# Second cross attention batch by batch with fp32 scores on both row halves, and the local attention's tiles pipelined anew

### Which function is being tuned?

```python
x = x + L0_xattn(...)        # cross attention, 16 heads of 8, relative positions
x = x + L0_ffn(layernorm(x)) # fake-quantised gate/up/down

def _L1_xattn_ref(q, k, v, ...):          # q = layernorm(x), k = v = ctx; 8 batches of 128 x 128
    wq = (q @ wq_w.T + wq_b).reshape(b, t, H, DH)      # H, DH = 16, 8
    wk = (k @ wk_w.T + wk_b).reshape(b, t, H, DH)
    wv = (v @ wv_w.T + wv_b).reshape(b, t, H, DH)
    scores = jnp.einsum('bthd,bshd->bhts', wq, wk) / jnp.sqrt(jnp.float32(DH))
    probs = jax.nn.softmax(scores, axis=-1)
    attn = jnp.einsum('bhts,bshd->bthd', probs, wv)
    return attn.reshape(b, t, d) @ wo_w.T + wo_b

def _layer(x, ...):                        # L1_ffn: two of these, 8 heads of 64
    h = shift_token(x)
    q, k, v = jnp.split(h @ wqkv, 3, axis=-1)
    q = l2norm(q) * qs; k = l2norm(k) * ksc
    q, k = rotary_xpos(q, k)
    sim = einsum(q * 8, k) with a band mask of 64
    o = softmax(sim) @ v
    x = x + o @ wo
    x = x + gated_gelu(layernorm(shift_token(x)))
```

### What does the change do?

In the second cross attention a batch's scores for both groups of heads are fp32 products of 64 rows each, group 0 on rows 0 to 63 and group 1 on rows 64 to 127, issued in turn. Queries and keys are projected once (all 128 rows) and read from PSUM once. The bf16 splits and the bf16 masked blocks are gone; the keys are masked once, in fp32, by 8 VectorE operations ahead of the first feed-forward's residual. Units go batch by batch, and the division is by pairs of batches. In the local attention the maximum is subtracted by TensorE in PSUM (two bf16 products with the negated maximum rounded to bf16), exp reads PSUM, the rotation reads PSUM and is summed on VectorE ahead of the sum of squares, the weighing goes to banks 5 and 6, and the order of tile parts on TensorE, VectorE and ScalarE changes.

```diff
+        kblk = view(blkf, 4096, HG, NB, P)
         R = view(blkf, 0, 2, T)
-        UQ = view(blkf, 2048, 2, T)
...
-            for g in range(G):
-                project(w_x1, A_WK, ctxT, g, g)
-            pe.wait_ge(sem("proj"), 6)
+            project(w_x1, B_WK, ctxT, 0, 0)
+            pe.wait_ge(sem("proj"), 5)
...
-            def scores1(u):
-                g, n = u // NB, u % NB
-                if u == 0:
-                    pe.wait_ge(sem("proj"), 8)
+            def scores1(n):
                 if n == 0:
-                    pe.wait_ge(sem("st_set"), 4 + g)
-                if n % 4 == 0:
-                    pe.wait_ge(sem("blocks"), 1 + 2 * g + n // 4)
-                if u >= 2:
-                    pe.wait_ge(sem("less_max"), u - 1)
-                for st, b in ((stA, 0), (stA, 1), (stB, 2)):
-                    for c in range(2):
-                        i = add(ps[:, 2 * (u % 2) + c, :], st[:, g, P * n:P * (n + 1)],
-                                blk[:, b, 4 * c:4 * c + 4, n, :], start=(b == 0))
-                i.then_inc(sem("scores1"), 1)
+                    pe.wait_ge(sem("proj"), 6)
+                    pe.wait_ge(sem("key_blocks"), 1)
+                else:
+                    pe.wait_ge(sem("less_max"), 2 * n)
+                for c in range(2):
+                    for g in range(G):
+                        r = 64 * g
+                        i = mm(ps[:, 2 * g + c, :].rearrange("p (h k) -> p h k", h=4),
+                               full[r:r + 64, 2, P * n:P * (n + 1)], kblk[r:r + 64, 4 * c:4 * c + 4, n, :],
+                               start=True, stop=True)
+                        if c == 1:
+                            i.then_inc(sem("scores1"), 1)
...
-            U = G * NB
-            for u in range(U + 2):
-                if u < U:
-                    scores1(u)
-                if 1 <= u <= U:
-                    turn1(u - 1)
-                if u >= 2:
-                    weigh1(u - 2)
+            scores1(0)
+            for n in range(NB):
+                turn1(2 * n)
+                if n + 1 < NB:
+                    scores1(n + 1)
+                if n >= 1:
+                    weigh1(2 * n - 1)
+                turn1(2 * n + 1)
+                weigh1(2 * n)
+            weigh1(2 * NB - 1)
...
+                def shift(n):
+                    pe.wait_ge(sem("lmax"), b + n + 1)
+                    for c in range(2):
+                        i = add(ps[:, 3 + c, :], ident_b[:, :],
+                                lneg[:, n % 2, 4 * c:4 * c + 4].rearrange("p (h o) -> p h o", o=1).to_broadcast([P, 4, P]))
+                    i.then_inc(sem("lshifted"), 1)
...
                 for n in range(NB):
+                    shift(n)
                     if n + 2 < NB:
                         qkv(n + 2)
                     if n + 1 < NB:
                         turn_qk(n + 1)
                     if n >= 1:
                         turn_o(n - 1)
+                    turn_p(n)
                     if n >= 1:
                         project_o(n - 1)
-                    turn_p(n)
                     if n + 1 < NB:
                         score(n + 1)
                     weigh(n)
...
-            split_moving(full[:, 0, :])
...
+            dve.wait_ge(sem("proj"), 5)
+            for h in range(HG):
+                i = v.tensor_scalar(kblk[:, h, :, :], full[:, 0, :].rearrange("p (n t) -> p n t", n=NB),
+                                    const[:, C_ROWMASK + h:C_ROWMASK + h + 1], None, ALU.mult)
+                if h < HG - 1:
+                    step(i)
+                else:
+                    i.then_inc(sem("key_blocks"), 1)
...
-            set_blocks(0, 0, 24)
-            dve.wait_ge(sem("proj"), 7)
-            split_stationary(full[:, 2, :], stA[:, 0, :], stB[:, 0, :], T).then_inc(sem("st_set"), 1)
             take_values(1)
...
-                if u < 3:
-                    set_blocks(1, 8 * u, 8 * u + 8)
-                if u == 3:
-                    dve.wait_ge(sem("blocks"), 2)
-                    split_moving(full[:, 1, :])
-                if 4 <= u < 7:
-                    if u == 4:
-                        dve.wait_ge(sem("scores1"), 4)
-                    set_blocks(0, 8 * (u - 4), 8 * (u - 3))
-                if u == 5:
-                    dve.wait_ge(sem("proj"), 8)
-                    split_stationary(full[:, 3, :], stA[:, 1, :], stB[:, 1, :], T).then_inc(sem("st_set"), 1)
-                if 8 <= u < 11:
-                    if u == 8:
-                        dve.wait_ge(sem("scores1"), NB)
-                    set_blocks(1, 8 * (u - 8), 8 * (u - 7))
-                if u >= 6 and (u - 6) % 4 == 0:
-                    divide(1, (u - 6) // 8, (u - 6) // 4 % 2)
-            divide(1, 1, 1)
+                if u >= 6 and u % 4 == 2:
+                    divide_pair((u - 6) // 4)
+            divide_pair(3)
...
-                    step(v.tensor_reduce(ss[:, :], SQ.rearrange("p (h j) -> p h j", j=LD), AX.X, ALU.add))
-                    settle()
-                    v.tensor_scalar(ss[:, :], ss[:, :], 1e-24, None, ALU.max).then_inc(sem("ss"), 1)
-                    u = heads(UQ[:, n % 2, :])
+                    u = ps[:, 0:2, :].rearrange("p s (h j) -> p s h j", h=LH)
                     tab = tabs[:, l, :, :, :].rearrange("p c s (o j) -> p c s o j", o=1)
-                    dve.wait_ge(sem("qkv_read"), b + n + 1)
                     if l == 0 and n == 0:
                         dve.wait_ge(sem("tables"), 1)
                     if n >= 2:
                         dve.wait_ge(sem("qkT_ps"), b + n - 1)
                     step(v.tensor_tensor(heads(R[:, n % 2, :]), u, tab[:, 0].to_broadcast([P, 2, LH, LD]), ALU.mult))
-                    if b + n >= 1:
-                        dve.wait_ge(sem("rot_sum"), b + n)
                     t2 = heads(T2)
                     step(v.tensor_tensor(t2[:, :, :, 0:32], u[:, :, :, 32:64],
                                          tab[:, 1, :, :, 0:32].to_broadcast([P, 2, LH, 32]), ALU.mult))
                     v.tensor_tensor(t2[:, :, :, 32:64], u[:, :, :, 0:32],
                                     tab[:, 1, :, :, 32:64].to_broadcast([P, 2, LH, 32]), ALU.mult)\
                         .then_inc(sem("rotated"), 1)
+                    settle()
+                    dve.wait_ge(sem("rotated"), b + n + 1)
+                    step(v.tensor_tensor(R[:, n % 2, :], R[:, n % 2, :], T2, ALU.add))
+                    step(v.tensor_reduce(ss[:, :], SQ.rearrange("p (h j) -> p h j", j=LD), AX.X, ALU.add))
+                    settle()
+                    v.tensor_scalar(ss[:, :], ss[:, :], 1e-24, None, ALU.max).then_inc(sem("ss"), 1)
...
-                for n in range(NB):
-
-                    s = ps[:, 3:5, :].rearrange("p b (h k) -> p (b h) k", k=P)
-                    dve.wait_ge(sem("lscores"), b + n + 1)
-                    step(v.tensor_reduce(m1[:, n % 2, :], s, AX.X, ALU.max))
-                    settle()
-                    if n >= 2:
-                        dve.wait_ge(sem("pT_ps"), 2 * (b + n - 1))
-                    v.tensor_tensor(S1[:, n % 2, :].rearrange("p (h k) -> p h k", h=LH), s,
-                                    m1[:, n % 2, :].rearrange("p (h o) -> p h o", o=1).to_broadcast([P, LH, P]),
-                                    ALU.subtract).then_inc(sem("lless_max"), 1)
-                    if n + 2 < NB:
-                        rotate(n + 2)
-                    if n >= 1:
-                        add_output(n - 1)
...
+                for n in range(NB):
+
+                    s = ps[:, 3:5, :].rearrange("p b (h k) -> p (b h) k", k=P)
+                    dve.wait_ge(sem("lscores"), b + n + 1)
+                    if n >= 2:
+                        dve.wait_ge(sem("lshifted"), b + n - 1)
+                    v.tensor_reduce(lneg[:, n % 2, :], s, AX.X, ALU.max, negate=True).then_inc(sem("lmax"), 1)
+                    if n >= 1:
+                        divide_output(n - 1)
+                    if 2 <= n + 1 < NB:
+                        unit_norm(n + 1)
                     if n + 2 < NB:
-                        unit_norm(n + 2)
+                        rotate(n + 2)
+                    if n >= 1:
+                        add_output(n - 1)
+                divide_output(NB - 1)
...
-            take_projection(6, w_x1, 2, 0, A_BQK, stA[:, 0, :])
-            take_projection(7, w_x1, 3, 2, A_BQK + 1, stA[:, 1, :])
+            take_projection(5, w_x1, 2, 0, B_BQK)
...
                 for n in range(NB):
+                    act.wait_ge(sem("lshifted"), b + n + 1)
+                    if n >= 2:
+                        act.wait_ge(sem("pT_ps"), 2 * (b + n - 1))
+                    a(S1[:, n % 2, :], ps[:, 3:5, :].rearrange("p b k -> p (b k)"), ACT.Exp).then_inc(sem("lexp"), 1)
+                    if n + 2 < NB:
+                        square(n + 2)
                     if n + 1 < NB:
                         take_turned_qk(n + 1)
```

(131 more changed lines are left out.)

12 lines of the change are left out of this document (5 added, 7 removed).

### Where does the old version spend its time?

The page is one execution under the profiler, slowest core; times in us unless marked ns, Lnnn a source line. Parts: engine busy times, 40 slices in busy tenths (PEclk is TensorE's granted clock), DMA queues, the critical chain, the costliest instruction groups (busy, mean ns, idle before and its releaser), DMA issues.

```text
span 643.8 us, 10253 instructions
## 1 busy us (share of the span) xinstructions
PE 490.7 (76%) x4272; PEld 365.6 (57%) x4273; DVE 436.1 (68%) x826; ACT 224.2 (35%) x369; POOL 64.6 (10%) x34
## 2 busy tenths in 40 slices
PE   4389999999443778898767788766696787886757
PEld 2188999898212356677734555555253555655524
DVE  6989877952778889785257877662338667774243
ACT  2224333220431233335134433532344334542222
POOL 3300000000000400000011211110102111111020
PEclk9789999995755777789667988969596788986569
DMA  8100000010000000000000000000000000000000
GB/s 360 58 2 3 3 4 3 3 35 1 1 0 0 1 1 1 0 2 1 2 0 0 1 1 0 2 1 0 0 1 0 1 0 2 1 1 1 0 0 34
DMA packets 1485, 8.43 MB, mean 13 GB/s; under 512 B 160, under 2 KB 160, under 8 KB 1184
## 3 DMA queue, kind: packets, MB, share of 16 engines
q1 hardware_dynamic: 1440, 7.78, 3.1%
HBM read 7.26 MB, written 0.52 MB: 12 GB/s over the span
## 4 chain that ended last, share of the span: by engine, by line
PE 48%; DVE 34%; ACT 12%; issue 5%; DMA 1%; ACTq 0%; DVEq 0%
PE ps L231 11%; PE ps L483 7%; PE ps L328 5%; PE ps L577 4%; DVE blk L673 4%; PE ps L448 4%; PE ps L496 3%; PE ps L542 2%; DVE blk L915 2%; ACT PT L1158 2%; PE ps L435 2%; ACT blk L1123 2%; ACT blk L1120 2%; PE ps L584 2%; DVE stats L608 2%
## 5 line engine op out<-in xcount | busy, mean ns | idle before, releaser
L483 PE MATMUL ps<-w_f,full 128*128 128x512 f32 x96 | 61.4, 789 | 17.1 <-DVE blk L963 11.2
L1226 POOL TENSOR_TENSOR blk<-blk 128x1024 f32<-128x1024 f32 x16 | 37.5, 2343 | 213.5 <-DVE blk L921 213.5
L905 DVE TENSOR_REDUCE ss<-blk 128x16 f32<-128x1024 f32 x16 | 19.5, 1219 | 50.4 <-ACT blk L1120 50.4
L231 PE MATMUL ps<-blk,stA 128*128 128x64 bf16 (+1 forms) x576 | 49.7, 227 | 4.1 <-issue 4.1
L483 PEld LDWEIGHTS ps<-w_f,full 128*128 128x128 f32 x96 | 23.6, 264 | 45.4 <-issue 44.9
L1148 ACT ACTIVATE blk<-ps 128x512 f32<-128x512 f32 x16 | 9.6, 597 | 104.9 <-PE ps L496 104.9
L1046 ACT ACTIVATE St<-ps 128x512 f32<-128x512 f32 x32 | 19.1, 598 | 73.9 <-PE ps L231 73.9
L231 PEld LDWEIGHTS ps<-blk,stA 128*128 128x128 bf16 x576 | 34.8, 104 | 14.5 <-issue 8.4
L231 PE MATMUL ps<-blk,stB 128*128 128x64 bf16 (+1 forms) x288 | 39.7, 228 | 0.0
L328 PE MATMUL ps<-V,PT 128*64 128x9 f32 x512 | 37.8, 213 | 0.0
L542 PE MATMUL ps<-blk,PT 128*128 128x65 f32 x256 | 35.0, 295 | 3.5 <-ACT PT L1165 3.5
(11 more groups left out here) (196 smaller groups left out, 1089.6 us busy)
## 6 DMA issues: line engine op xcount, KB each, us to landing
w_f<-f_dram SPq DMA_DIRECT2D x2, 1689.0 KB, 13.6
w_x<-l_dram SPq DMA_DIRECT2D x1, 774.0 KB, 6.5
w_f<-ffn_dram SPq DMA_DIRECT2D x1, 561.0 KB, 8.2
w_f<-l_dram SPq DMA_DIRECT2D x1, 514.0 KB, 3.6
X<-x_dram SPq DMA_DIRECT2D x1, 512.0 KB, 3.6
ctxT<-ctxT_dram SPq DMA_DIRECT2D x1, 512.0 KB, 4.8
OT<-maskT_dram SPq DMA_DIRECT2D x1, 512.0 KB, 7.3
out_dram<-Z SPq DMA_DIRECT2D x1, 512.0 KB, 2.6
```

The costliest lines, as they stand in the source:

```text
L231: return mm(out, l, r, start=start, stop=False, skip_group_check=True)
L483: i = mm(ps[:, c, :], hT[:, n, :], W[:, F_QKV + 512 * c:F_QKV + 512 * (c + 1)], start=True, stop=True)
L905: step(v.tensor_reduce(ss[:, :], SQ.rearrange("p (h j) -> p h j", j=LD), AX.X, ALU.add))
L1226: g_.tensor_tensor(R[:, n % 2, :], R[:, n % 2, :], T2, ALU.add).then_inc(sem("rot_sum"), 1)
```

### How long did it take before?

| what | us |
|---|---|
| median of 3 runs | 645.08 (642.61 to 645.52) |
| profiled execution, its time | 645.61 |
| its span | 643.8 |
| TensorE busy | 490.7 (76%) |
| VectorE busy | 436.1 (68%) |
| ScalarE busy | 224.2 (35%) |
| GpSimd busy | 64.6 (10%) |
| mean granted TensorE clock | 0.814 of full |
| local q, k, v products (L483) | 61.4 in 96 records |
| masked key blocks (L687) | 26.0 in 96 |
| subtraction of the maximum, second attention (L870) and local (L949) | 19.6 in 16, each |
| GpSimd's sum in the rotation (L1226) | 37.5 in 16 |
| one unit's scores, six bf16 products, at 290.54 in the chain | 1.31 |
| one unit's eight transposes, at 291.94 in the chain | 1.06 |

### What was expected?

VectorE's splits and masks bound the second attention's first half, TensorE its second; a VectorE, ScalarE and TensorE ring bound the local tiles. Start 6, attention 21, before it 2 and local tiles 16 off 645 gave 600 us, 582 to 620.

### Faster or slower?

Change in run time: -8.0%.

The changed kernel took 597.51 us (median of 4 runs, 588.65 to 603.27) against 645.14 before; the ratio is 0.9199, 95% interval 0.9079 to 0.9319. Two of the four runs (597.8 and 603.27 us) count as slow, being more than 1.5% above the fastest, and the ratio is that of the other two (588.65 and 597.22). The profiled execution is the one of 597.8 us.

What follows compares the result with a forecast made beforehand.

Steps and rivals of the forecast that it cites:

- The total: Whole kernel: 645 - 6 - 21 - 2 - 16 = 600 us, 582 to 620; chance of faster 0.94.
- Two terms: Second cross attention, first scores to last weighing, 21 us less; local tiles, 16 us less.
- First scores about 6 us earlier after the query projection: Second cross attention's start: one query projection, fewer readings and no split bring first scores some 6 us earlier.
- Ahead of the projection 2 us: Before the second attention: a split leaves (4 us), eight masks come partly under the down projection; about 2 us less.
- The attention itself, 21 us less: Second cross attention: sixteen units take 66 us, plus 5 for the first at low clock: 71 instead of 92.
- the price of a unit: Second cross attention: scores, transposes (1.06) and weighing (1.69) need 3.7 us of TensorE a unit, about 4.1 with stalls.
- The row halves overlap: Second attention's scores: two row halves overlap, so four paired 512-column fp32 products take 1.8 us per batch.
- The local tiles, 1 us less in each of 16: Local attention: period falls from 12.6 to 11.6 us, TensorE about 11 and VectorE some 9.5 a tile; 16 less.
- both ends of the period: Local tiles: 12.6 us before, from one tile's chain of waits; 11.6 us expected after, with TensorE's stalls.
- The way to the other side, 655 us with the low clock throughout: Fp32 scores hold TensorE's low clock: unit about 7 us, no local gain, near 655 us; chance of slower 0.04.

### Why the total was right, and which two of its terms were not

The main cause of the measured outcome is the new order of the local attention's tiles. The local part of the change alone, on the kernel before, took 613.25 us against 644.99; the two loops of 8 tiles went from 125.0 and 129.6 us to 112.7 and 111.7, 30.2 us of the 47.8 that the trace lost. With the subtraction, ScalarE's copy of q and k and GpSimd's sum all put back in the new order, the loops took 117.0 and 113.7 us (the kernel 599.67 us, the changed one 597.51), and with all that work in the old order, the new attention beside it, 128.5 and 126.3 us (the kernel 627.13 us). So the order is worth 24.1 us and the work taken away 6.3. With the work left out, but the scaling to unit norm put back right behind the rotation, the loops took 137.1 and 133.7 us and the kernel 645.32.

- **The total.** 600 us was forecast, 597.51 measured. Two terms missed by about 15 us each, in opposite directions. That the total came out so close is luck.
- **First scores about 6 us earlier after the query projection: right.** 11.4 us became 5.3 us, since one projection, one reading and no split stand between. Ahead of the projection 2 us were forecast and 3.6 measured; the split had also held back the row statistics.
- **The attention itself, 21 us less: wrong, 6.0 measured.** The failed step is the price of a unit (one batch for one group of heads, 16 in all), 3.7 us of TensorE and 4.1 with stalls, which took the scores, the transposes at 1.06 us and the weighing at 1.69 from rows at the full clock. At the full clock the price holds: in one batch the chain has 1.88 + 0.93 + 1.69 + 0.93 + 1.97 = 7.4 us, 3.7 a unit. But the mean granted clock from first scores to last weighing was 0.72, not full (0.80 before); batches took from 7.6 us at the full clock to 11.0, and the scores of six of the eight took 3.3 to 3.8 us. VectorE's 27 us of splits and masks were indeed gone; what they had hidden was a TensorE that is busy 81 us at such a clock, and this became the bound. The same attention took 86.1, 80.5 and 77.1 us in three kernels that do not differ in it, at mean clocks of 0.72, 0.79 and 0.82: between 6 and 15 us less than before, in no trace the 21.
- **The row halves overlap: right.** Four 64-row products took 1.97 us at the full clock, against 1.8 forecast. At the low clock four took 3.7 us, and with the products of one half issued by themselves two took 3.71, as long as two of 128 rows (3.78). The Trainium skill, in "TensorEngine Tiling (Array Packing)", section "Key Properties", says that different tiles of the array can execute in parallel; the trace agrees.
- **The local tiles, 1 us less in each of 16: wrong on the good side, about 2 us each, 30 in all.** The failed step is both ends of the period. Before, I read 12.6 us from a tile that was among the fast ones, while others in the same chain took 13.8 and 13.9. After, I expected about 11 us of TensorE's work a tile and 11.6 with its stalls; it was 9.87 us of work at the full clock and a period of 10.74. The clock has a part in this: the q, k, v products of a tile take 2.59 us now and took 4.3 in the slower tiles before, where the mean clock during them was 0.62 to 0.65. The short wait ahead of them does not explain that by itself, since the fast tile had the same 1.12 us of idle time and its products took 2.81 us at the full clock.
- **Why the order does it.** Before, one ring held everything: exp, square and copies on ScalarE, rotation and division on VectorE, q, k, v products or scaling, transposes, exp. Now the scaling of tile n + 1 happens one turn later, behind the maximum of tile n, the q, k, v products have banks of their own and need not wait for the division, and the rotation of tile n + 2 has a whole tile of time. The chain through a tile is then TensorE's own work and ScalarE's reading of the transposed queries and keys. Putting the scaling back alone cost 47.8 us, more than the whole order had brought, because the q, k, v products of the new order stand behind the shift by the maximum and so came into the ring; what the banks, the early square and the other moves are worth each was not measured.
- **The way to the other side, 655 us with the low clock throughout: it did not come.** The mean clock of the attention lay between the low level (0.50) and the full one. Issuing one half's scores at a time did bring that state: the granted clock was 0.50 for 125 us and the kernel took 652.76 us. That this is near the 655 is chance, since a unit took 8.8 us and not 7, while the local loops, at 111.6 and 109.4 us, kept all of their gain, where none was expected. The Trainium skill, in "TensorE: Matmul & The Clock Gate", section "What's actually happening", says that the clock is set by how busy TensorE has been recently. For that run this does not agree if busy means the busy share in the profile, which was 125.00 of 125.00 us. Nor do waits alone settle it: with about 1 us of idle time in each batch the attention had a mean clock of 0.64 (the kernel took 618.64 us), but the inner local tiles, with 0.87 us of idle time in each 10.74, had the full clock.

What stays open: why the clock falls in the attention of the changed kernel although TensorE hardly idles there, and why the same attention was granted 0.72 in one execution and 0.82 in another. The orders tried show what goes with a lower clock (a wait in each batch, half of the rows unused), none what holds it up. A run with 128-row bf16 scores in the new batch order was not made.

### What carries over to other kernels?

When several engines work on tiles in a ring, find which piece of the next tile stands between two uses of the slowest engine, and move it behind that use; here the new order was worth 24 us in the two local loops, undoing one move of it cost 48, and all the work taken off the other engines was worth 6. Price TensorE's work at the clock that the trace grants in that stretch, not at the full clock of its best rows, and read a tile's period from several tiles. Compare a part of a kernel by its own stretch of the trace as well as by the total, as the rest can be slower or faster from one execution to the next. Products on half of the rows paid here only when the other half's stood right beside them.

### What did the runs show of the hardware that I had not expected?

- A TensorE that the profile shows busy without a gap was granted 0.50 of its full clock, the low level, for 125 us. Its work was 64-row fp32 products of one half at a time, fp32 transposes and 9-column weighings.
- The same attention code took 86.1 us at a mean clock of 0.72, 80.5 at 0.79 and 77.1 at 0.82, in kernels that differ only behind it.
- The two row halves overlap also when both products of one half are issued before both of the other: 1.99 us for the four at the full clock, in either order.
- With GpSimd's 2.35 us sum beside it, a VectorE operation on 16 elements took 1.30 us, against 0.17 in the changed kernel, and ended with that sum (at 369.97 and 369.93 us). The Trainium skill, in "SBUF — State Buffer", section "SBUF: two separate sides", says that these two engines share a port pair under an exclusive lock; the trace agrees. The wait is off the chain of waits in that tile and on it in another of the same run (the first line below). In the kernel before, a like operation beside GpSimd's sum stands on the chain with 1.35 us in the fast tile (the second line). The run with the work put back does not price this wait by itself.

```profile
391.21 1.30 DVE ss L910
411.06 1.35 DVE lnt L623
```
